# Loading each 2 MB chunk of an adjacency strip as two 1 MB transfers, with a semaphore for each half

### What does this kernel compute?

```python
h = jnp.maximum(_layernorm(x, axis=-1), 0.0)      # x: 8192 x 64, adj: 8192 x 8192, float32
x = x + _L0_gnn_ref(h, t, adj, B, W1, b1, W2, b2)
h = jnp.maximum(_layernorm(x, axis=-1), 0.0)
x = x + _L1_gnn_ref(h, adj, W, att_self, att_neigh, bias)

def _L0_gnn_ref(X, t, Wt, B, W1, b1, W2, b2):
    h = jnp.tanh(jnp.concatenate([X, tcol], axis=1) @ W1 + b1)
    XB = X @ B.T
    return h @ W2 + b2 + Wt @ XB - jnp.sum(Wt, axis=1, keepdims=True) * XB

def _L1_gnn_ref(X, A, W, att_self, att_neigh, bias):
    feats = (X @ W).reshape(-1, H, D)              # 8 heads of 8
    scores = leaky_relu(a_self.T[:, :, None] + a_neigh.T[:, None, :], 0.2)
    scores = scores + (-10000000000.0 * (1.0 - A))[None, :, :]
    out = einsum('hij,jhd->ihd', softmax(scores), feats) + bias
    return relu(out.reshape(-1, H * D))
```

### What was edited?

The ring's semaphore for each slot becomes two, one for each half of the chunk, and each load becomes two transfers of 1 MB (128 partitions x 8 KB), one behind the other on the same queue. TensorE's products of a chunk wait for the first half, and ahead of the fifth of the eight column blocks for the second. ScalarE, VectorE and the row sums of strip 0 wait for both halves, with one more wait each and, on ScalarE and VectorE, one more semaphore count. Slots are freed as before.

```diff
-        chunk_in = [sem(f"chunk_in{r}") for r in range(RING)]
+        first_in = [sem(f"first_in{r}") for r in range(RING)]
+        second_in = [sem(f"second_in{r}") for r in range(RING)]
...
+            def load_halves(c, src):
+                sp.dma_start(slot(c)[:, 0:HALF], src[:, 0:HALF]).then_inc(first_in[c % RING], 16)
+                sp.dma_start(slot(c)[:, HALF:2 * HALF], src[:, HALF:2 * HALF]).then_inc(second_in[c % RING], 16)
+
             load_x(0, 0, 2 * CB)
-            sp.dma_start(slot(0), adj_t[0]).then_inc(chunk_in[0], 16)
+            load_halves(0, adj_t[0])
             load_x(1, 2 * CB, NB)
             for n in range(1, RING):
-                sp.dma_start(slot(n), adj_t[n]).then_inc(chunk_in[n], 16)
+                load_halves(n, adj_t[n])
...
                 src = adj_t[bass.ds(s * NC + c, 1)].rearrange("a p f -> (a p) f")
-                sp.dma_start(slot(c), src).then_inc(chunk_in[c % RING], 16)
+                load_halves(c, src)
...
-                act.wait_ge(chunk_in[c % RING], s * (16 * NC // RING) + 16 * (c // RING + 1))
+                act.wait_ge(first_in[c % RING], s * (16 * NC // RING) + 16 * (c // RING + 1))
+                act.wait_ge(second_in[c % RING], s * (16 * NC // RING) + 16 * (c // RING + 1))
+                act.sem_inc(act_past, 1)
...
-                dve.wait_ge(chunk_in[c % RING], s * (16 * NC // RING) + 16 * (c // RING + 1))
+                dve.wait_ge(first_in[c % RING], s * (16 * NC // RING) + 16 * (c // RING + 1))
+                dve.wait_ge(second_in[c % RING], s * (16 * NC // RING) + 16 * (c // RING + 1))
+                dve.sem_inc(dve_past, 1)
...
-            def arrived(s, c):
-                pe.wait_ge(chunk_in[c % RING], s * (16 * NC // RING) + 16 * (c // RING + 1))
-
-            def products(c):
-
+            def arrived(s, c, half):
+                pe.wait_ge(half[c % RING], s * (16 * NC // RING) + 16 * (c // RING + 1))
+
+            def products(s, c):
+
+                arrived(s, c, first_in)
                 for b in range(CB):
+                    if b == CB // 2:
+                        arrived(s, c, second_in)
                     at = (b % 2) * D
                     last = pe.matmul(acc[0][at:at + D, :], x_pb[:, c * CB + b, :], slot(c)[:, b * W:(b + 1) * W],
                                      start=(c == 0 and b < 2), stop=(c == NC - 1 and b >= CB - 2))
...
             for c in range(NC):
-                arrived(0, c)
+                arrived(0, c, first_in)
+                arrived(0, c, second_in)
                 last = sums(c)
...
-                products(c).then_inc(pe_chunk, 1)
+                products(0, c).then_inc(pe_chunk, 1)
```

More of the change, by code:

```diff
@@ L348, in load_first @@
                 sp.wait_ge(half_done, c - RING + 1)
-                sp.dma_start(slot(c), adj_t[c]).then_inc(chunk_in[c % RING], 16)
+                load_halves(c, adj_t[c])
             for c in range(RING, NC):
@@ L1240, in strip @@
                 for c in (0, 1, 2):
-                    arrived(s, c)
-                    products(c).then_inc(pe_chunk, 1)
+                    products(s, c).then_inc(pe_chunk, 1)
                 pe.wait_ge(rows_copied, s)
@@ L1249, in strip @@
                 for c in (3, 4):
-                    arrived(s, c)
-                    products(c)
+                    products(s, c)
                 paired_sums(s, 2)
```

### What does the profiler show before the change?

The page is one execution under the profiler, slowest core; times in us unless marked ns, Lnnn a source line. Parts: engine busy times, 40 slices in busy tenths (PEclk is TensorE's granted clock), DMA queues, the critical chain, the costliest instruction groups (busy, mean ns, idle before and its releaser), DMA issues.

```text
span 787.6 us, 13206 instructions
## 1 busy us (share of the span) xinstructions
PE 686.5 (87%) x4470; PEld 244.2 (31%) x4470; DVE 652.8 (83%) x987; ACT 592.4 (75%) x507; POOL 280.3 (36%) x229
## 2 busy tenths in 40 slices
PE   4899999999999999999999999999999999983000
PEld 1233333333333332333333333333233333332000
DVE  4685898999898989989899989898998989898210
ACT  3889888888888888888898888888888888872000
POOL 8000404031120404040403112040585878885674
PEclk9999999999999999999999999999999999996555
DMA  8999899999999999999999999999999999951152
GB/s 326 415 416 431 338 433 399 423 386 424 394 410 431 370 430 371 429 371 431 371 430 373 429 388 413 428 371 432 364 417 417 420 391 423 412 181 29 34 117 20
DMA packets 32848, 285.28 MB, mean 362 GB/s; under 512 B 6608, under 2 KB 13120, under 8 KB 16320
## 3 DMA queue, kind: packets, MB, share of 16 engines
q1 hardware_dynamic: 23168, 275.00, 84.3%
q0 software_dynamic: 7360, 7.99, 4.1%
q10 hardware_dynamic: 2304, 2.10, 0.8%
HBM read 277.69 MB, written 7.37 MB: 362 GB/s over the span
## 4 chain that ended last, share of the span: by engine, by line
DVE 32%; issue 30%; POOL 5%; ACT 5%; DMA 5%; DVEq 2%; POOLq 0%; ACTq 0%; SPq 0%
DVE work L781 12%; DVE work L770 6%; ACT work L583 5%; DMA ring<-in_adj_t 4%; DVE work L777 3%; DVE work L787 2%; DVE idx_cls L808 2%; POOL out L538 2%; POOL gathered L489 1%; DVE top_cls L804 1%; POOL cand L475 1%; DVE work L790 1%; POOL work L529 1%; DVE x_tq L924 1%; DVE tmp L921 1%
## 5 line engine op out<-in xcount | busy, mean ns | idle before, releaser
L583 ACT CAST work<-ring 128x4096 f16<-128x4096 f32 x128 | 457.8, 3603 | 58.8 <-DVE work L777 21.3
L1163 PE MATMUL acc<-ring,x_pb 128*64 128x512 f32 x2048 | 458.6, 599 | 6.8 <-DMA ring<-in_adj_t 6.5
L781 DVE TENSOR_TENSOR work<-work 128x4096 f16<-128x4096 f16 x96 | 219.9, 2291 | 23.2 <-ACT work L583 21.1
L1163 PEld LDWEIGHTS acc<-ring,x_pb 128*64 128x64 f32 x2048 | 141.0, 137 | 311.7 <-issue 279.9
L770 DVE TENSOR_TENSOR work<-ring 128x2048 f32<-128x2048 f32 x90 | 204.6, 2288 | 7.6 <-issue 3.6
L475 POOL DMA_INDIRECT cand<-in_adj,cls_row x72 | 124.8, 1733 | 89.8 <-DVE cls_row L812 68.6
L470 POOL DMA_DIRECT2D agg_dram<-agg x15 | 9.0, 602 | 326.2 <-ACT agg L616 326.1
L489 POOL DMA_INDIRECT gathered<-agg_dram,best x64 | 95.2, 1488 | 24.9 <-issue 18.6
L1181 PE MATMUL row_sums<-work,ones_cols 128*32 128x512 f32 x720 | 91.1, 599 | 3.2 <-DVE work L770 3.2
L1171 PE MATMUL row_sums<-ring,ones_cols 128*32 128x512 f32 x608 | 71.4, 606 | 13.4 <-DMA ring<-in_adj_t 13.4
L777 DVE TENSOR_TENSOR work<-work 128x4096 f16<-128x4096 f16 x16 | 36.6, 2285 | 1.8 <-ACT work L583 1.8
(11 more groups left out here) (177 smaller groups left out, 490.6 us busy)
## 6 DMA issues: line engine op xcount, KB each, us to landing
ring<-in_adj_t SPq DMA_DIRECT2D x128, 2048.0 KB
agg_dram<-agg POOLq DMA_DIRECT2D x20, 128.0 KB, 19.7
x_tq<-in_x SPq DMA_DIRECT2D x1, 2048.0 KB, 18.5
raw_dram<-feat_stage ACTq DMA_DIRECT2D x16, 128.0 KB
x_pb<-in_x SPq DMA_DIRECT2D x1, 1536.0 KB, 14.4
out<-gathered SPq DMA_DIRECT2D x1, 1536.0 KB
cand<-in_adj,cls_row POOLq DMA_INDIRECT x72
gathered<-agg_dram,best POOLq DMA_INDIRECT x64, 3.4
```

What stands on the lines that cost most here:

```text
L583: act.copy(half_chunk[c % 2], slot(c)).then_inc(half_done, 1)
L781: dve.tensor_tensor(half_max, half_max, half_chunk[c % 2], ALU.max).then_inc(max_done, 1)
L1163: last = pe.matmul(acc[0][at:at + D, :], x_pb[:, c * CB + b, :], slot(c)[:, b * W:(b + 1) * W], start=(c == 0 and b < 2), stop=(c == NC - ...
```

### How fast was the old version?

| | |
|---|---|
| measured time | 790.41 us |
| the profiled execution: its own time, its span | 789.35 us, 787.6 us |
| TensorE busy | 686.5 us (87%) |
| VectorE busy | 652.8 us (83%) |
| ScalarE busy | 592.4 us (75%) |
| products (L1163): one, idle before them, of it released by the ring's load | 599 ns, 6.8 us, 6.5 us |
| queue 1 (the ring and other loads): packets, MB, share of 16 engines' span | 23168, 275.00, 84.3% |
| queue 10: packets, MB, share | 2304, 2.10, 0.8% |

### What did the forecast say?

TensorE was taken to set the pace in the fifteen looped strips, transfers close behind. Of at most 21 us from vanished waits, less slot waits, added waits and packets, a third, 7 us, was kept: 783 us, between 772 and 796.

### What happened to the run time?

Change in run time: +0.8%.

The kernel after takes 796.66 us (median of 4 runs, 796.13 to 797.57), the kernel before 790.42 us beside it: ratio 1.008, 95% interval 1.0064 to 1.0096. It is slower by 6.2 us. The forecast was 7 us faster, 783 us, with a range from 772 to 796.

The account below looks back on a forecast made before the run.

Parts of the forecast that it names:

- TensorE's waits for the ring would vanish: In the fifteen looped strips, waits ahead of chunks 7 and 2, costing 1.4 us a strip, would both go.
- a third would be kept, 7 us: Of at most 15 x 1.4 = 21 us from TensorE's vanished waits, the kernel would gain 7 us.
- these two engines hold the slots: Slots refill only after VectorE and ScalarE read whole chunks; SyncE's loads wait 14.7 and 10.4 us on them in 44 us.
- a TensorE that runs ahead to meet the next chunk unloaded: In the loop, VectorE and ScalarE get no chunk earlier, so most of the 21 us would not be kept.
- TensorE sets the pace, with the transfers close behind: In the fifteen looped strips of about 42.8 us, TensorE is nearly always busy and lacks data twice a strip.
- The packets would cost the DMA engines about 9 us, part of it hidden: 16,384 more packets at about 9 ns each cost the 16 engines 9 us, part hidden in their idle time.
- Each of VectorE and ScalarE gains a wait and a count per chunk: An added cost on both engines at each chunk, named without a size.
- The way to a slower kernel: Halves slow the ring, chunks reach ScalarE and VectorE 0.1 us later; 120 chunks cost 12 us, about 800 us; slower 0.28.

### Why was the prediction wrong?

The prediction forecast 7 us faster; the kernel became 6.2 us slower, 0.8% (0.64 to 0.96). **The main cause:** the change pays twice, in shorter packets and in added waits, and the idle time that it takes from TensorE was hardly on the path that sets the end. Packets of 8 KB instead of 16 KB, alone and in a single transfer of 2 MB, cost 0.72% (0.53 to 0.91). The added waits and counts alone cost 0.56% (0.39 to 0.73), of which the one on VectorE alone brings 0.41% (0.25 to 0.57). With the change made except for the early start the kernel was 0.99% slower (0.83 to 1.15), so the early start gives back about 0.2%, which these intervals do not clear of zero.

Point by point:

- *TensorE's waits for the ring would vanish, since the products of the first half last longer than the second half still needs to land.* Right: idle time for the ring ahead of the products went from 6.5 us to 0.7, and the products of three chunks now run in one block.
- *Of all that these waits cost TensorE, at most 21 us, a third would be kept, 7 us.* This step failed. Between the change without and with the early start TensorE's idle time for the ring at the products falls from 17.8 to 0.7 us, and the time by about 0.2%, some 1.5 us. Most of the rest, 13.5 us, stands in two other rows of TensorE: waits for VectorE's chunk sums rise from 0.5 to 9.6 us, and for ScalarE's copy of the turned features from 0.5 to 4.9 us. TensorE arrives earlier at what VectorE and ScalarE make from whole chunks. The prediction saw that these two engines hold the slots, and kept a third all the same. It expected a TensorE that runs ahead to meet the next chunk unloaded; with 0.7 us of idle time for the ring it did not, and waited for the two engines' results instead. The chain of waits (the work that ended last, followed back through what released it) over two strips in the middle of the loop has no TensorE in it before the change; the profile page's sum of the whole chain names none either.
- *TensorE sets the pace, with the transfers close behind.* Not borne out. TensorE was busy for 251 us of the 256 that six strips took, more than any other engine, yet the chain there runs through VectorE (busy for 235 us) and ScalarE, and taking 17 us of idle time from TensorE was worth some 1.5 us.
- *The packets would cost the DMA engines about 9 us, part of it hidden.* The size was right: the time of the ring's queue rose by 9.7 us with short packets in one transfer (spread over 16 engines, about 9 ns of one engine for each of 16,384 more) and by 8.8 us with the change. But the sum gave it no share of its own, and more than half of it came through: 0.72% is 5.7 us, and the medians differ by 5.1. It was hidden only in strips 6 to 11 (255.47 us for these six, 255.90 before), where the chain of waits does not run through the ring's loads, and came out ahead of these strips and behind them (2.7 and 1.7 us in one profiled execution); in strips 1 to 5 the ring's loads were 18.1% of the chain. The Trainium skill, DMA: Bandwidth & Descriptors, section "Why small descriptors are slow (HBM only)", gives each packet a fixed overhead and calls joining descriptors worth it only up to 256 B. The measured 9 ns for each added packet are in line with an overhead per packet; that it is the same at every length is not shown. It counted here at 8 KB, far above 256 B, and for the kernel's time that measurement decides.
- *Each of VectorE and ScalarE gains a wait and a count per chunk.* Named, with no price. On VectorE it widened the gap ahead of two chunk sums in each strip of the loop, those behind a short instruction, by about 0.12 us each, some 0.25 us a strip; ahead of sums behind a 2.3 us instruction it cost nothing. No engine has a larger part of the chain before than VectorE (32% of the span), and with this wait and count alone the kernel took 3.3 us more.
- *The way to a slower kernel: halves that reach VectorE and ScalarE later by 0.1 us a chunk, 800 us.* Near in time, and right in that the loop through the slots closes without TensorE. But it had no cost for the waits, which alone make 0.56%, so that its nearness is in part luck.

What stays open: whether and how the two costs overlap (alone they make 1.28%, together 0.99%, a difference at the edge of the intervals), why short packets put the ring's loads into the chain in some strips and not in others, and whether the early start is worth anything beyond the noise of these runs.

### What carries over to other kernels?

Idle time ahead of an engine is worth at most what the chain of waits gives it. Here the chain over two strips before the change never visited TensorE, and filling TensorE's gaps moved most of them to its next waits. Price each added wait and count on the engine that the chain does visit, and by its place: here it cost nothing behind a 2.3 us instruction and about 0.12 us behind a short one, and that alone outweighed the early start (3.3 us against some 1.5, which the noise does not rule out to be nothing). And a longer time of the transfers is a cost to be put into the sum wherever the chain runs through them: packets of half the length, at 8 KB, cost nothing in six strips with the DMA engines busy for 98% of the time, and about 4 us ahead of them and behind them.

### What did the runs show of the hardware that was not expected?

- Two transfers of 64 partitions x 16 KB, in place of one of 128, brought the whole kernel to 1,197 us and more, with the DMA engines busy throughout, at some 230 GB/s in the first half of it and up to 323 later, where the loop had 400. The Trainium skill, SBUF — State Buffer, section "Door 1: The DMA port swizzle", says that partitions 0 to 63 reach 8 of the memory's 16 ports and gives about 218 GB/s as the limit. The rate of the first half lies 5% above that, near what one half of the partitions would get by itself; the later 323 GB/s lie well above it, so if that limit holds, the two halves, issued one behind the other, ran side by side in part by then. Which port each packet took is not seen in the trace, and why the rate rose stays open.
- A wait that is already met, with its count, is not always free on VectorE. In the middle of the loop it widened the gap behind an instruction of 0.17 us from 0.07 to 0.19 us and behind one of 0.42 us from 0.29 to 0.42 us, and opened none behind one of 2.29 us; the issue time ahead of all 90 chunk sums went from 3.6 to 7.6 us.
